# A last stage in which two chunks of rows share their square root, reciprocal and shift

## The chip, the cores and the metric

The kernel runs on one core of a Trainium2 chip. The metric is the device time of one launch in microseconds (us). Before the change three runs took 419.73, 418.01 and 419.73 us, the median being 419.73. Lower is better. Engines are called by the profile's names: PE is TensorE, PEld its weight loads, DVE is VectorE, ACT is ScalarE, POOL is GpSimd and SP is SyncE, which here only issues transfers.

## The reference, cut to what matters

The input x has 64 batches of 128 rows of 128 features. Two blocks follow one another, each added to its input and followed by a layer normalisation of every row:

```python
x = _layernorm(x + gnn_with_lstms(x, adj, ...), axis=-1)      # block 0
x = _layernorm(x + gnn_with_batchnorms(x, adj, ...), axis=-1) # block 1

def _layernorm(x, axis=-1, eps=1e-05):
    m = jnp.mean(x, axis=axis, keepdims=True)
    v = jnp.var(x, axis=axis, keepdims=True)
    return (x - m) / jnp.sqrt(v + eps)
```

Block 1 ends in a batch normalisation over all rows, which is one scale and one shift for each feature. Then come the addition of x and the second layer normalisation. Everything is float32.

## The kernel before, in words

Every engine has one list of instructions, written out by hand in its order, and runs it in that order. Semaphores that only count up connect the lists (`wait_ge(semaphore, value)`). The 64 batches are worked in 16 chunks (`CHUNKS`) of four batches (`NB`). One chunk is a tile of 128 partitions (positions) by four batches by 128 features.

The change lies in the last stage, `third_pass`, which begins when the scale and shift of the last batch normalisation are known. For a chunk c it runs as follows:

- The batch-normalised outputs are scaled and shifted in place: chunks 0 and 1 by DVE and ACT in halves, the others by POOL (`scale_outputs`), two chunks ahead of its other work.
- PE puts x1 of the chunk into one PSUM bank (`kept_rows`, L1009, one matmul of 512 columns against the identity) and adds the outputs, turned, in four transposes (L1029, `mix_made`). It does `kept_rows` three chunks ahead. There are eight banks, so `kept_rows(c)` for c of 8 and more waits until chunk c-8 has been written out of its bank (`wait_ended`). Chunks 14 and 15 (`TAIL`) take their two halves from different banks.
- DVE takes the statistics of the four batches (`ln_stats`, L754, four instructions) and joins them to mean and variance (`ln_aggr`, L760, four instructions, raising `var_out`).
- ACT takes the square root of the four variances plus epsilon (`ln_root`, L766, 128x4, raising `root_out`).
- DVE makes the reciprocal of it (`ln_rstd`, L770, 128x4, raising `rstd_out`).
- POOL negates the mean (L781) and multiplies it by the reciprocal (L787, raising `shift_out`). Both are in `ln_shift`.
- ACT writes the normalised rows as scale times row plus shift, one instruction of 128x128 for each batch (`ln_by_act`, L796, raising `part_a`). It writes the first `end_by_act(c)` batches; DVE writes the rest (L1288, raising `part_b`), without the shift.
- SP stores the chunk (L872). For chunk 15 ACT issues the transfer of the first half itself (L1124), behind its last row, and SP that of the second.

In a "row" below the four batches of a chunk are meant, each written by one instruction. `end_by_act` is 3 for even chunks, 4 for odd ones, 3 for chunk 13 and 2 for chunks 14 and 15, so that ACT writes 52 rows and DVE 12.

The engines run the chunks with offsets: in round j DVE takes the statistics of chunk j-1 (`START`), then the reciprocal of chunk j-2 (`END_DVE`), then joins the statistics of chunk j-1, then writes its rows of chunk j-2. ACT in round j writes the rows of chunk j-3 (`END_ACT`) and then takes the root of chunk j-1. POOL in round j scales chunk j+2 and makes the shift of chunk j-2. So ACT's list before reads root 0, root 1, rows 0, root 2, rows 1, root 3, rows 2 and so on.

The small tiles (`mean_var`, `root`, `rstd`, `neg_mean`, `shift_row`) and the output tiles `normed` exist four times (`RING`); a chunk c uses number c % 4, and a `normed` tile may be written again when its transfer has landed (`stored`).

Of the kernel before, what the change touches and what calls it, by code (L numbers as in the profile page):

```python
# [18 lines left out]
ACT = mybir.ActivationFunctionType  # L19
# [8 lines left out]
NB = 4  # L28
COLS = NB * T
SLOTS = 2  # L30
X_SLOTS = 3
CHUNKS = B // NB
# [47 lines left out]
def need(engine, counter, value):  # L80

    if value > 0:
        engine.wait_ge(counter, value)


def at_chunk(j, stage):

    c = j - stage
    return c if 0 <= c < CHUNKS else None
# [20 lines left out]
def build(nc, x, x_turned, adj, Wg0, Wg1, graph_bias, vectors, Wih, Whh, W1, W2, out):  # L110
    x_v = x
    out_v = out
    with ExitStack() as kept:
# [7 lines left out]
        whole = Space(nc, SB_START, gnn_start - MORE - SB_START)  # L121
# [43 lines left out]
        for x_, space in enumerate((work_a, work_b)):  # L165
# [8 lines left out]
        RING = 4  # L174
        x1 = gnn2.tile("x1", [128, B, D])
# [9 lines left out]
        LATE = CHUNKS - 4  # L185
        agg2 = [hh_piece[c % SLOTS if c < LATE + SLOTS else len(hh_piece) - CHUNKS + c] for c in range(CHUNKS)]
        st = [whole.tile(f"st{k}", [128, NB, 6]) for k in range(RING)]
        mean_var = [whole.tile(f"mean_var{k}", [128, NB, 2]) for k in range(RING)]
        neg_mean, root, rstd, shift_row = (
            [whole.tile(f"{n}{k}", [128, NB, 1]) for k in range(RING)] for n in ("neg_mean", "root", "rstd", "shift_row"))  # L190
        mean = [mean_var[k][:, :, 0:1] for k in range(RING)]
        eps, warm = whole.tile("eps", [128, 1]), whole.tile("warm", [128, 1])
        minus_half = whole.tile("minus_half", [128, NB])
# [337 lines left out]
        EARLY = 4  # L531
# [186 lines left out]
        BY_ACT = range(0, 3)  # L718
# [10 lines left out]
        SECOND_BANK = {TAIL: 0, TAIL + 1: 1}  # L729
        MAIN = NB // 2  # L730
        mix_bank = bank

        def end_by_act(c):

            return 2 if c >= CHUNKS - 2 else 3 if c == CHUNKS - 3 else 3 + c % 2

        def parts_by_dve(c):

# [24 lines left out]
        def ln_root(act, n, k):  # L763

            act.wait_ge(var_out, n + 1)
            nc.scalar.activation(root[k][:, :, 0], mean_var[k][:, :, 1], ACT.Sqrt, bias=eps[:, 0:1]).then_inc(root_out, 1)  # L766
# [26 lines left out]
        def ln_by_act(act, n, k, rows_of, target_of, batches):  # L793
            act.wait_ge(shift_out, n + 1)
            for b in batches:
                last = nc.scalar.activation(target_of(b), rows_of(b), ACT.Identity, bias=shift_row[k][:, b, :],  # L796
                                            scale=rstd[k][:, b, :])
            last.then_inc(part_a, 1)

        def mix_rows(c):  # L800

            def rows(b):
                second = c >= TAIL and b >= MAIN
                return mix_bank[SECOND_BANK[c] if second else c % len(bank)][:, b * D:(b + 1) * D]

            return rows
# [72 lines left out]
        def pool_gnn2(pool):  # L879
            nc.gpsimd.memset(eps[:, :], EPS).then_inc(eps_made, 1)  # L880
            for n in range(3):
                nc.gpsimd.memset(bst[n][:, 6 * JOINED[n]:6 * JOINED[n] + 1], float(JOINED[n] * COLS)).then_inc(counts_made, 1)

            def sum_positions(c, steps):

                here = batches_of(c)
                summed = h_sum[c].rearrange("p b (w s) -> p w s b", s=SKIPS)[:, :, steps, :]
                hi, lo = (h[:, :, here].bitcast(F32).rearrange("p (w s) b -> p w s b", s=SKIPS)[:, :, steps, :] for h in (H_hi, H_lo))
                return nc.gpsimd.tensor_tensor(summed, hi, lo, ALU.add)  # L889

            def sum_unwritten(c):

                step, slot = divmod((c - 4) // 2, SLOTS)
                if c < 4:
                    for y in range(SLOTS):
                        pool.wait_ge(state_out[y], STEPS_BEFORE[LAST - 1])
                elif c % 2 == 0:
                    pool.wait_ge(state_out[slot], STEPS_BEFORE[LAST - 1] + step + 1)
                sum_positions(c, slice(0, SKIPS - 1)).then_inc(unwritten_summed, 1)

            def sum_written(c):
                wait_final_states(pool, c)
                pool.wait_ge(unwritten_summed, c + 1)
                sum_positions(c, slice(SKIPS - 1, SKIPS)).then_inc(hsum_out, 1)

            def normalise(c):
                ln_shift(pool, c, c % RING)
                normalise_rows(c)

            def normalise_rows(c):  # L910
                k = c % RING
                mine = x1[:, c * NB + POOL1.start:c * NB + POOL1.stop, :]
                shape = [128, POOL1.stop - POOL1.start, D]
                nc.gpsimd.tensor_tensor(mine, res[k][:, POOL1, :], mean[k][:, POOL1, :].to_broadcast(shape),
                                        ALU.subtract).then_inc(centred, 1)
                pool.wait_ge(centred, c + 1)
                nc.gpsimd.tensor_tensor(mine, mine, rstd[k][:, POOL1, :].to_broadcast(shape), ALU.mult).then_inc(part_b, 1)

            def third_pass(j):
                if j + SCALED_AHEAD == CHUNKS - 1:  # L920
                    pool.wait_ge(o_out, CHUNKS)
                if j + SCALED_AHEAD < CHUNKS:
                    scale_outputs(nc.gpsimd, j + SCALED_AHEAD, scaled_by_pool)
                c = at_chunk(j, END_DVE)
                if c is not None:
                    ln_shift(pool, CHUNKS + c, c % RING)

            for c in range(CHUNKS):
                sum_unwritten(c)
            for c in range(SUMMED_EARLY):  # L930
                if c == 2:
                    pool.wait_ge(state_out[1], STEPS_BEFORE[LAST] + 1)
                sum_written(c)
            for first in range(0, EARLY, SLOTS):
                for c in range(first, first + SLOTS):
                    early_rstd(pool, c, c % RING)
                    ln_shift(pool, c, c % RING)
                for c in range(first, first + SLOTS):
                    normalise_rows(c)
            for j in range(EARLY + LN_END, CHUNKS + LN_END):  # L940
                if SUMMED_EARLY <= j < CHUNKS:
                    sum_written(j)
                normalise(j - LN_END)
            pool.wait_ge(bn2_done, 1)
            for j in range(CHUNKS + END_DVE):
                third_pass(j)
# [115 lines left out]

        def act_ln_end(act, c):
            k = c % RING
            ln_by_act(act, c, k, lambda b: res[k][:, b, :], lambda b: x1[:, c * NB + b, :], BY_ACT)

        def act_aggregated(act, c):
            k = c % SLOTS
# [3 lines left out]
        def act_gnn2(act):  # L1072
# [36 lines left out]
                                     ACT.Relu, bias=shift[:, h, :], scale=scale[:, h, :]).then_inc(hh_out, 1)  # L1109

            def third_pass(j):
                c = at_chunk(j, END_ACT)
                if c is not None:
                    ring = c % RING
                    if c >= TAIL:
                        need(act, stored[ring], 16 * (c // RING))
                    elif end_by_act(c) < NB:
                        act.wait_ge(part_b, CHUNKS + parts_by_dve(c))
                    else:
                        need(act, stored[ring], 16 * (c // RING))  # L1120
                    ln_by_act(act, CHUNKS + c, ring, mix_rows(c), lambda b: normed[ring][:, b, :], range(end_by_act(c)))
                    if c == CHUNKS - 1:
                        act.wait_ge(part_a, CHUNKS + c + 1)
                        act.dma_start(out_v[:, c * NB:c * NB + MAIN, :], normed[ring][:, 0:MAIN, :]).then_inc(stored[ring], 16)  # L1124
                c = at_chunk(j, START)
                if c is not None:
                    ln_root(act, CHUNKS + c, c % RING)

            act_aggregated(act, 1)
            act_ln_end(act, EARLY - 1)  # L1130
# [80 lines left out]
        def dve_gnn2(dve, begun):  # L1211
# [60 lines left out]
            def third_pass(j):  # L1272

                start, end = at_chunk(j, START), at_chunk(j, END_DVE)
                if start is not None:
                    k = start % RING
                    dve.wait_ge(mix_made, start + 1)
                    ln_stats(st[k], mix_rows(start))
                if end is not None:
                    ln_rstd(dve, CHUNKS + end, end % RING)  # L1280
                if start is not None:
                    ln_aggr(dve, CHUNKS + start, start % RING)
                if end is not None and end_by_act(end) < NB:
                    e = end % RING
                    need(dve, stored[e], 16 * (end // RING))
                    dve.wait_ge(rstd_out, CHUNKS + end + 1 - EARLY)
                    for b in range(end_by_act(end), NB):
                        last = nc.vector.tensor_scalar(normed[e][:, b, :], mix_rows(end)(b), mean[e][:, b, 0:1], rstd[e][:, b, 0:1],  # L1288
                                                       ALU.subtract, ALU.mult)
                    last.then_inc(part_b, 1)  # L1290
# [91 lines left out]
```

## Time and profile before

| what | us |
|---|---|
| three runs, median | 419.73 (418.01 to 419.73) |
| the profiled execution, its own time | 418.02 |
| its span, first to last instruction | 415.8 |
| busy in the span: PE | 403.2 |
| busy in the span: DVE | 351.6 |
| busy in the span: ACT | 296.4 |
| busy in the span: POOL | 95.9 |

All times below are from one profiled execution and count from the start of its span. A row of a timeline gives the start, the duration, the engine, the line of the kernel, the operation, the tile written and the tiles read, and how many such instructions followed one another without another in between; what stands in square brackets is the time that the engine sat idle before it and what ended that. Instructions of ACT and DVE overlap: the next one starts before the recorded end of the one before it, so that a duration is longer than the step from start to start. A row of the chain of waits is one link of the chain that ended last.

### The profile page before, as it was taken

To read this page: it belongs to the slowest core of one execution; us is meant where nothing else is said; L and a number is where in the kernel's file an instruction comes from. 1 tells how busy PE (TensorE), PEld (TensorE's weight loads), DVE (VectorE), ACT (ScalarE), POOL (GpSimd) and SP (SyncE) were. 2 spreads that over 40 slices of the span, in tenths; PEclk is the share of its full clock that TensorE was granted. 3 is DMA by queue.
4 is the path that set the end of the run, shared out by engine and by line. 5 is a ranking of instruction groups with operands and counts; after the bars stand their busy time and mean duration, and the time that the engine had idled before them with its cause. 6 is when DMAs were issued, how large, how long until landed. Compare 5 with 4: busy or idle time off the path is not lost.

```text
span 415.8 us, 6076 instructions
## 1 busy us (share of the span) xinstructions
PE 403.2 (97%) x2023; PEld 320.4 (77%) x2023; DVE 351.6 (85%) x789; ACT 296.4 (71%) x545; POOL 95.9 (23%) x186
## 2 busy tenths in 40 slices
PE   8999999999999999999999999999999998999991
PEld 8999999987878889999999778878876665344561
DVE  2689998899978779778776999879888999898996
ACT  2566666678668668586676566664789999897597
POOL 2655010000000000000000554441662553000582
PEclk9999999999999999999999999999999999999998
DMA  6433110000100000000000000001102230000045
GB/s 194 150 102 101 53 32 21 2 0 2 50 0 2 0 1 2 0 2 0 1 2 0 0 2 0 2 2 50 52 0 76 78 87 17 0 0 0 27 178 203
DMA packets 9038, 15.48 MB, mean 37 GB/s; under 512 B 1200, under 2 KB 2736, under 8 KB 9008
## 3 DMA queue, kind: packets, MB, share of 16 engines
q1 hardware_dynamic: 7488, 12.41, 9.4%
q0 software_dynamic: 656, 2.10, 1.4%
q10 hardware_dynamic: 864, 0.59, 0.5%
q8 instruction: 16, 0.26, 0.3%
q14 instruction: 14, 0.11, 0.1%
HBM read 10.90 MB, written 4.19 MB: 36 GB/s over the span
## 4 chain that ended last, share of the span: by engine, by line
PE 77%; DVE 11%; ACT 9%; issue 1%; DMA 1%; ACTq 0%; DVEq 0%; POOL 0%; POOLq 0%
PE bank L561 10%; PE bank L563 10%; PE bank L562 10%; PE bank L573 6%; PE bank L575 6%; PE bank L574 6%; PE bank L1005 5%; PE bank L337 3%; ACT normed L796 3%; PE bank L346 3%; PE bank L329 3%; PE bank L361 3%; PE bank L321 3%; DVE st L754 3%; PE bank L322 3%; PE bank L323 3%
## 5 line engine op out<-in xcount | busy, mean ns | idle before, releaser
L615 ACT ACTIVATE gate<-bank,gate_bias 128x512 f32<-128x512 f32 (+1 forms) x182 | 114.6, 668 | 47.9 <-PE bank L575 47.9
L889 POOL TENSOR_TENSOR x<-H_hi,H_lo 128x384 f32<-128x384 f32 (+1 forms) x32 | 29.1, 932 | 201.2 <-DVE H_lo L681 185.4
L561 PE MATMUL bank<-H_hi,w_hi 128*128 128x512 f32 (+1 forms) x182 | 71.0, 390 | 0.7 <-DVE H_lo L681 0.7
L563 PE MATMUL bank<-H_hi,w_lo 128*128 128x512 f32 (+1 forms) x182 | 70.5, 388 | 0.0
L562 PE MATMUL bank<-H_lo,w_hi 128*128 128x512 f32 (+1 forms) x182 | 70.5, 387 | 0.0
L573 PE MATMUL bank<-state_hi,w_hi 128*128 128x512 f32 (+1 forms) x128 | 49.1, 383 | 0.0
L575 PE MATMUL bank<-state_hi,w_lo 128*128 128x512 f32 (+1 forms) x128 | 48.8, 381 | 0.0
L574 PE MATMUL bank<-state_lo,w_hi 128*128 128x512 f32 (+1 forms) x128 | 48.7, 380 | 0.0
L621 ACT ACTIVATE cell_tanh<-cell 128x512 f32<-128x512 f32 (+1 forms) x50 | 30.5, 611 | 20.0 <-DVE cell L659 19.0
L649 DVE TENSOR_TENSOR cell_in<-gate,gate 128x512 f32<-128x512 f32 (+1 forms) x32 | 22.0, 689 | 26.7 <-ACT gate L615 26.6
L393 ACT ACTIVATE p_gate<-bank,gate_bias 128x512 f32<-128x512 f32 x48 | 32.3, 689 | 15.2 <-PE bank L323 15.0
L561 PEld LDWEIGHTS bank<-H_hi,w_hi 128*128 128x128 f32 x182 | 34.2, 188 | 7.6 <-DVE H_lo L681 1.2
L563 PEld LDWEIGHTS bank<-H_hi,w_lo 128*128 128x128 f32 x182 | 34.2, 188 | 6.8
L562 PEld LDWEIGHTS bank<-H_lo,w_hi 128*128 128x128 f32 x182 | 34.2, 188 | 6.4
L666 DVE TENSOR_TENSOR state<-gate,cell_tanh 128x512 f32<-128x512 f32 (+1 forms) x50 | 34.3, 686 | 2.3 <-ACT cell_tanh L621 2.1
L462 DVE TENSOR_TENSOR z<-bank,bias_all 128x512 f32<-128x512 f32 x32 | 21.8, 683 | 10.1 <-PE bank L361 9.7
L573 PEld LDWEIGHTS bank<-state_hi,w_hi 128*128 128x128 f32 x128 | 24.0, 188 | 4.3 <-DVE state_lo L681 0.4
L965 PE MATMUL bank<-hh,w1T 128*128 128x512 f32 x56 | 26.9, 600 | 0.4 <-ACT hh L1070 0.3
L575 PEld LDWEIGHTS bank<-state_hi,w_lo 128*128 128x128 f32 x128 | 24.0, 188 | 4.0
L574 PEld LDWEIGHTS bank<-state_lo,w_hi 128*128 128x128 f32 x128 | 24.0, 188 | 4.0
L681 DVE TENSOR_TENSOR state_lo<-state,state_hi 128x512 fp32r<-128x512 f32 (+1 forms) x32 | 24.1, 754 | 1.1
L656 DVE TENSOR_TENSOR cell<-gate,cell 128x512 f32<-128x512 f32 (+1 forms) x32 | 24.1, 754 | 0.0
(124 smaller groups left out, 828.2 us busy)
## 6 DMA issues: line engine op xcount, KB each, us to landing
xr<-in_x_dram SPq DMA_DIRECT2D x16, 256.0 KB, 2.7
out_dram<-normed SPq DMA_DIRECT2D x15, 256.0 KB, 2.0
xs<-in_x_turned_dram SPq DMA_DIRECT2D x14, 256.0 KB, 2.7
w_nat<-in_Wih_dram POOLq DMA_DIRECT2D x4, 256.0 KB, 3.1
w_nat<-in_Whh_dram POOLq DMA_DIRECT2D x3, 256.0 KB, 3.1
xs<-in_x_turned_dram ACTq DMA_DIRECT2D x2, 128.0 KB, 3.4
xs<-in_x_turned_dram SPq DMA_DIRECT2D x2, 128.0 KB, 3.6
wg<-in_Wg_dram SPq DMA_DIRECT2D x2, 64.0 KB, 3.2
```

The source lines that it names most:

```text
L393: nc.scalar.activation(p1_gate[lstm % SLOTS][g][:, :], gate_bank[g][:, :], FUNCS[g], bias=gate_bias[:, g:g + 1]).then_inc(p1_gates_out, 1)
L561: nc.tensor.matmul(ps, w_hi[p - 1][0][:, g, :], in_hi, start=True, stop=False)
L562: nc.tensor.matmul(ps, w_hi[p - 1][0][:, g, :], in_lo, start=False, stop=False)
L563: last = nc.tensor.matmul(ps, w_lo[p - 1][0][:, g, :], in_hi, start=False, stop=step == 0)
L573: nc.tensor.matmul(ps, w_hi[p - 1][1][:, g, :], state_hi[x][:, 0:n], start=False, stop=False)
L574: nc.tensor.matmul(ps, w_hi[p - 1][1][:, g, :], state_lo[x][:, 0:n], start=False, stop=False)
L575: nc.tensor.matmul(ps, w_lo[p - 1][1][:, g, :], state_hi[x][:, 0:n], start=False, stop=True).then_inc(gates_made[x], 1)
L615: nc.scalar.activation(gate[x][g][:, 0:n], gate_bank_of(x, g)[:, 0:n], FUNCS[g], bias=gate_bias[:, j:j + 1]).then_inc(gates_out[x], 1)
L621: nc.scalar.activation(cell_tanh[x][:, 0:n], cell[x][:, 0:n], ACT.Tanh).then_inc(tanh_out[x], 1)
L666: nc.vector.tensor_tensor(state[x][:, 0:n], gate[x][O][:, 0:n], cell_tanh[x][:, 0:n], ALU.mult).then_inc(state_made[x], 1)
L889: return nc.gpsimd.tensor_tensor(summed, hi, lo, ALU.add)
L965: nc.tensor.matmul(hid_bank[k][h][:, :], w1T[:, h, :], agg2[c], start=True, stop=True).then_inc(hid_made, 1)
```

## The change

The small tiles of the four ring places are put side by side in one tile each, so that one instruction can cover two chunks. Chunks 2 to 13 (`PAIRED`) form six pairs (2 and 3, 4 and 5, up to 12 and 13). For a pair one root, one reciprocal, one negation and one product are issued, each over eight values in a partition. The instructions stand where the odd chunk c of the pair had its own: the reciprocal in DVE's round c+2, the shift in POOL's round c+2. ACT's root of a pair stands in round c+1, in which ACT writes the rows of chunk c-2: after the first two of these rows, with the rest behind it. The counters rise by two for a pair. `end_by_act` also changes: chunk 0 stays at 3 rows and chunk 1 at 4, chunks 2 to 13 have 4 for even and 3 for odd ones, chunks 14 and 15 stay at 2. ACT writes 53 rows then and DVE 11.

ACT's list after it reads: root 0, root 1, rows 0 (three), two rows of 1, root of 2 and 3, two rows of 1, four rows of 2, two rows of 3, root of 4 and 5, one row of 3, four rows of 4, and so on to one row of 11, four rows of 12, root 14, three rows of 13, root 15, two rows of 14, two rows of 15.

```diff
-        mean_var = [whole.tile(f"mean_var{k}", [128, NB, 2]) for k in range(RING)]
-        neg_mean, root, rstd, shift_row = (
-            [whole.tile(f"{n}{k}", [128, NB, 1]) for k in range(RING)] for n in ("neg_mean", "root", "rstd", "shift_row"))
+        mean_var_ring = whole.tile("mean_var", [128, RING * NB, 2])
+        rings = [whole.tile(n, [128, RING * NB, 1]) for n in ("neg_mean", "root", "rstd", "shift_row")]
+        neg_mean_ring, root_ring, rstd_ring, shift_ring = rings
+        mean_var = [mean_var_ring[:, k * NB:(k + 1) * NB, :] for k in range(RING)]
+        neg_mean, root, rstd, shift_row = ([ring[:, k * NB:(k + 1) * NB, :] for k in range(RING)] for ring in rings)
...
+        PAIRED = range(SLOTS, CHUNKS - 2)
 
         def end_by_act(c):
 
-            return 2 if c >= CHUNKS - 2 else 3 if c == CHUNKS - 3 else 3 + c % 2
+            return 2 if c >= CHUNKS - 2 else NB - (c % 2 if c in PAIRED else 1 - c % 2)
...
+        def pair_root(act, c):
+            here = ring_pair(c)
+            act.wait_ge(var_out, CHUNKS + c + 1)
+            nc.scalar.activation(root_ring[:, here, 0], mean_var_ring[:, here, 1], ACT.Sqrt, bias=eps[:, 0:1]).then_inc(root_out, 2)
+
+        def pair_rstd(dve, c):
+            here = ring_pair(c)
+            dve.wait_ge(root_out, CHUNKS + c + 1 - EARLY)
+            nc.vector.reciprocal(rstd_ring[:, here, 0], root_ring[:, here, 0]).then_inc(rstd_out, 2)
+
+        def pair_shift(pool, c):
+            here = ring_pair(c)
+            pool.wait_ge(var_out, CHUNKS + c + 1)
+            nc.gpsimd.tensor_scalar(neg_mean_ring[:, here, 0], mean_var_ring[:, here, 0], -1.0, None, ALU.mult).then_inc(neg_out, 2)
+            pool.wait_ge(neg_out, CHUNKS + c + 1)
+            pool.wait_ge(rstd_out, CHUNKS + c + 1 - EARLY)
+            nc.gpsimd.tensor_tensor(shift_ring[:, here, 0], neg_mean_ring[:, here, 0], rstd_ring[:, here, 0], ALU.mult).then_inc(shift_out, 2)
...
@@ POOL, third_pass
                 c = at_chunk(j, END_DVE)
-                if c is not None:
+                if c in PAIRED:
+                    if c % 2 > 0:
+                        pair_shift(pool, c)
+                elif c is not None:
                     ln_shift(pool, CHUNKS + c, c % RING)
...
@@ ACT, third_pass
-                c = at_chunk(j, END_ACT)
+                c, start = at_chunk(j, END_ACT), at_chunk(j, START)
                 if c is not None:
                     ring = c % RING
-                    if c >= TAIL:
+                    if c >= TAIL or end_by_act(c) == NB:
                         need(act, stored[ring], 16 * (c // RING))
-                    elif end_by_act(c) < NB:
+                    else:
                         act.wait_ge(part_b, CHUNKS + parts_by_dve(c))
-                    else:
-                        need(act, stored[ring], 16 * (c // RING))
-                    ln_by_act(act, CHUNKS + c, ring, mix_rows(c), lambda b: normed[ring][:, b, :], range(end_by_act(c)))
+                    first = NB // 2 if start in PAIRED and start % 2 > 0 else 0
+                    if first > 0:
+                        ln_by_act(act, CHUNKS + c, ring, mix_rows(c), lambda b: normed[ring][:, b, :], range(first))
+                        pair_root(act, start)
+                    ln_by_act(act, CHUNKS + c, ring, mix_rows(c), lambda b: normed[ring][:, b, :], range(first, end_by_act(c))).then_inc(part_a, 1)
...
-                c = at_chunk(j, START)
-                if c is not None:
-                    ln_root(act, CHUNKS + c, c % RING)
+                if start is not None and start not in PAIRED:
+                    ln_root(act, CHUNKS + start, start % RING)
...
@@ DVE, third_pass
-                if end is not None:
+                if end in PAIRED:
+                    if end % 2 > 0:
+                        pair_rstd(dve, end)
+                elif end is not None:
                     ln_rstd(dve, CHUNKS + end, end % RING)
```

`ring_pair(c)` is the slice of the ring that holds chunks c-1 and c. `ln_by_act` returns its last instruction instead of raising `part_a` itself, and its callers raise it.

## Rows read from the trace of the kernel before

**Rows 1.** Chain of waits, last stage: start us, us, engine and what.
```profile
393.41 0.30 ACT root L766
...
412.41 0.05 issue
412.46 0.80 ACT normed L796 x2
```

**Rows 2.** Busy time of ACT over two of five stretches of two chunks.
```profile
core 0: us, ACT busy (x), PEclk, DMA share, GB/s
394.97:397.74 2.77, 2.77 (x10) 1.00 0.46 173
...
406.06:408.83 2.77, 2.77 (x10) 1.00 0.50 185
```

**Rows 3.** Timeline of ACT, last stage: start us, us, operation.
```profile
390.61 0.30 ACT L766 ACTIVATE root<-mean_var,eps 128x4 f32<-128x4 f32 x1 [1.41 <-DVE mean_var L760]
...
394.99 0.30 ACT L766 ACTIVATE root<-mean_var,eps 128x4 f32<-128x4 f32 x1
395.17 1.16 ACT L796 ACTIVATE normed<-bank,shift_row,rstd 128x128 f32<-128x128 f32 x3
396.20 0.32 ACT L766 ACTIVATE root<-mean_var,eps 128x4 f32<-128x4 f32 x1
...
403.30 0.41 ACT L766 ACTIVATE root<-mean_var,eps 128x4 f32<-128x4 f32 x1
...
411.35 0.45 ACT L766 ACTIVATE root<-mean_var,eps 128x4 f32<-128x4 f32 x1
...
413.29 0.36 ACTq L1124 DMA_DIRECT2D out_dram<-normed  x1
```

**Rows 4.** Timeline of DVE, last stage.
```profile
389.27 0.89 DVE L754 BATCH_NORM_STATS2 st<-bank 128x6 f32<-128x128 f32 x4
390.19 0.38 DVE L760 BATCH_NORM_AGGREGATE mean_var<-st 128x2 f32<-128x6 f32 x4
390.57 0.89 DVE L754 BATCH_NORM_STATS2 st<-bank 128x6 f32<-128x128 f32 x4
391.38 0.16 DVE L770 RECIPROCAL rstd<-root 128x4 f32<-128x4 f32 x1
...
392.08 0.88 DVE L754 BATCH_NORM_STATS2 st<-bank 128x6 f32<-128x128 f32 x4
...
393.30 0.86 DVE L754 BATCH_NORM_STATS2 st<-bank 128x6 f32<-128x128 f32 x4
...
394.49 0.38 DVE L1288 TENSOR_SCALAR normed<-bank,mean_var,rstd 128x128 f32<-128x128 f32 x1
394.78 0.88 DVE L754 BATCH_NORM_STATS2 st<-bank 128x6 f32<-128x128 f32 x4
...
403.75 0.18 DVE L770 RECIPROCAL rstd<-root 128x4 f32<-128x4 f32 x1
```

**Rows 5.** Timeline of POOL, last stage.
```profile
393.19 0.20 POOL L787 TENSOR_TENSOR shift_row<-neg_mean,rstd 128x4 f32<-128x4 f32 x1 [0.37 <-DVE rstd L770]
...
404.07 0.20 POOL L787 TENSOR_TENSOR shift_row<-neg_mean,rstd 128x4 f32<-128x4 f32 x1 [0.44 <-DVE rstd L770]
...
412.16 0.20 POOL L787 TENSOR_TENSOR shift_row<-neg_mean,rstd 128x4 f32<-128x4 f32 x1 [0.54 <-DVE rstd L770]
```

**Rows 6.** Timeline of PE, last stage.
```profile
393.82 0.60 PE L1029 MATMUL bank<-ident,hid 128*128 128x128 f32 x4
...
395.12 0.60 PE L1029 MATMUL bank<-ident,hid 128*128 128x128 f32 x4
...
406.39 0.70 PE L1009 MATMUL bank<-x,ident 128*128 128x256 f32 x2 [0.71 <-ACT normed L796]
406.93 1.04 PE L1029 MATMUL bank<-ident,hid 128*128 128x128 f32 x8
```

**Rows 7.** The page's list of DMA issues: KB each, us to landing.
```profile
out_dram<-normed SPq DMA_DIRECT2D x15, 256.0 KB, 2.0
```

More of the change, by code:

```diff
@@ L797, in ln_by_act, with ring_pair @@
                                             scale=rstd[k][:, b, :])
-            last.then_inc(part_a, 1)
+            return last
+        def ring_pair(c):
+            return slice((c - 1) % RING * NB, ((c - 1) % RING + 2) * NB)
+        def pair_root(act, c):
[13 more added lines that the diff above has]
+            nc.gpsimd.tensor_tensor(shift_ring[:, here, 0], neg_mean_ring[:, here, 0], rstd_ring[:, here, 0], ALU.mult).then_inc(shift_out, 2)
         def mix_rows(c):
@@ L1064, in act_ln_end @@
             k = c % RING
-            ln_by_act(act, c, k, lambda b: res[k][:, b, :], lambda b: x1[:, c * NB + b, :], BY_ACT)
+            ln_by_act(act, c, k, lambda b: res[k][:, b, :], lambda b: x1[:, c * NB + b, :], BY_ACT).then_inc(part_a, 1)
         def act_aggregated(act, c):
```

## The prediction

> **What bounds the kernel now.** I read the chain of waits first, from its end. Only the last stage is touched, and there the chain enters ACT at 393.41 us and stays on it until the last rows, 412.46 to 413.26; almost everything between is rows (L796) and roots (L766) [rows 1]. The table of stretches says the same: cut into five stretches of two chunks, ACT is busy for the whole 2.77 us of each, at a granted PE clock of 1.00 [rows 2]. So two chunks cost 2.77 us now. The timeline of ACT splits it: the step from a root to the next row is 0.18 us (394.99 to 395.17), three rows take 1.03 us (395.17 to 396.20), that is 0.343 a row [rows 3]. Seven rows and two roots: 7 x 0.343 + 2 x 0.185 = 2.77.
>
> DVE is close behind. From statistics to statistics it needs 1.22 us in a round in which it writes no row (392.08 to 393.30) and 1.48 in one with a row (393.30 to 394.78), 2.70 for two chunks [rows 4]. PE needs 1.30 us a chunk (393.82 to 395.12), 2.60 for two [rows 6].
>
> After ACT's last row come its transfer, issued at 413.29 [rows 3], and 2.5 us to the end of the span at 415.8. The change leaves both alone.
>
> The question for this change is what ACT does between a root and the first row that needs it. Root, reciprocal on DVE, product on POOL and row are a chain over three engines. Before, root c is followed by the rows of c-1 and by root c+1 before the rows of c come: three or four rows and two root steps, 1.4 to 1.7 us, stand in front.
>
> **The price of that chain.** Where nothing waits it is made of three parts.
> - Root to reciprocal: a root that finds ACT idle takes 0.30 us (390.61) [rows 3]; late in the stage a root takes 0.41 (403.30) to 0.45 (411.35), as the records grow while ACT is full. The reciprocal of chunk 9 starts at 403.75, which is 0.04 behind the end of its root [rows 3, 4]. I take 0.35 (the lower figure, a little growth and the hand-over); ends 0.33 and 0.50.
> - Reciprocal to product: 403.75 to 404.07, 0.32 [rows 4, 5]. POOL negates earlier, so that only the product is behind the reciprocal.
> - Product to row: 412.16 [rows 5] to the row at 412.46 [rows 1], 0.30; lower end 0.24, the 0.20 of the product and a hand-over of 0.04.
>
> Together 0.97 us, with ends of 0.88 and 1.11 (the chain of chunk 15 itself, 411.35 to 412.46).
>
> **The change part by part.**
>
> *Roots of ACT.* Six of sixteen go. At 0.185 each that is 1.11 us less. A root of eight values instead of four is taken at the same price: seven rows of 128 values each step by 0.343, so four values more are worth hundredths at most.
>
> *Row of ACT.* 53 instead of 52, as chunk 12 has four: 0.34 us more. ACT's list is then 0.77 us shorter, if it never waits.
>
> *Reciprocals of DVE.* Six go, and nothing comes back. The joining of the statistics waits for their last write: without a reciprocal between them it starts 0.92 us after the first statistics (389.27 to 390.19). With one between them it starts at the same distance: a round without a row is 1.22, of which the four joinings are 0.30. The reciprocal stands in time that was empty [rows 4]. DVE's pace stays 2.70 for two chunks; the one row less (0.29, from 394.49 to 394.78) is late in the stage. If that cover were not there, it would be six times about 0.1.
>
> *POOL.* Six negations and six products fewer, on an engine with time to spare. Its scalings run two chunks ahead, two of PE's steps of 1.30 [rows 6], and a pair's shift now waits once where there were two waits. I cost this at nothing; the first 0.7 us of a late scaling would fall into PE's idle time before 406.39 [rows 6].
>
> *First pair.* ACT's rows of 1 begin after the product of chunk 1 (393.19 + 0.20) [rows 5], at about 393.42. Two of them end their steps at 394.11. Then the root of 2 and 3 waits for the variance of chunk 3: statistics at 393.30, + 0.92 to the joining, + 0.42 to a root (390.19 to 390.61) [rows 3, 4] = 394.64. This wait of 0.53 is new: before, root 3 came at 394.99, behind four rows, when the variance was there. The reciprocal of the pair stands on DVE behind the statistics of 4 (394.22 + 0.30 = 394.52, + 0.81 as from 390.57 to 391.38 [rows 4]), so at 395.33; product 395.64; rows of 2 at 395.94.
>
> *Every later pair.* ACT has four rows of the even chunk, two of the odd one, then the next root: 6 x 0.343 = 2.06 us. Behind this root only **one** row remains before the rows that need it: 0.185 + 0.343 = 0.53 us of cover for a chain of 0.97. ACT stands idle for 0.44 in each pair, and a pair costs 2.06 + 0.97 = 3.03 us where it cost 2.77. That is a closed circle: no engine is full in it. The reciprocal on DVE comes as soon as the root is there, since 2.70 is less than 3.03, so DVE is held for 0.3 a pair and no longer sets the pace.
>
> Roots therefore at 395.94 + 2.06 = 398.00 (4 and 5), and after four circles of 3.03 at 410.12 (12 and 13). Rows of 12 at + 0.97 = 411.09; four rows, root 14 at 412.46; three rows (0.185 + 1.03), root 15 at 413.68; two rows of 14; rows of 15 when their shift is there, 413.68 + 0.97 = 414.65 (their place in the list is free at 414.55). Last rows + 0.80 [rows 1] = 415.45. Before it was 413.26: **2.2 us later**.
>
> *What is late with it.* PE may refill a bank only when its chunk is out. Its last such wait is for rows 9 and ends at 406.39; from there it takes 1.6 us to have chunks 14 and 15 complete (406.93 + 1.04) [rows 6]. After the change rows 9 end about 407.75, chunk 14 is complete near 408.9, and DVE comes to it near 409.3, as it is held by the circle. So this stays hidden by 0.4. A store lands in about 2.0 us [rows 7], and four output tiles in turn leave a microsecond more than that.
>
> On these figures the profiled execution goes from 418.02 to 420.2. The median of the runs shown is 1.7 us above that execution; with the same step it is 421.9.
>
> The row above gives 0.343 us for a row's step, the price that enters the circle. The Trainium skill (ScalarE: Activation LUTs, section What ACT_TABLE_LOAD costs) prices an ACTIVATE at about 186 ns + 0.833 ns an element, 93 ns more for every pointer operand, less 93 ns of overlap: an estimate of 0.386 for such a row. By it a pair would go from 3.07 to 3.29, and the loss would be some 0.2 us smaller than by the trace; the trace decides here.
>
> **The rivals.**
>
> *The chain is hidden; ACT stays full.* Had the reciprocal and product come within 0.53 us of the root, ACT would be bound by 7 x 0.343 + 0.185 = 2.59 and DVE by 2.70. DVE then sets the pace: statistics of 4 at 394.52, of 14 at 394.52 + 5 x 2.70 = 408.02, of 15 at 409.50 where they are at 410.02 now: 0.5 us faster, 419.2. For it speaks that ACT really is full now and loses 0.77 us of work. Against it: no sum of rows brings the chain under 0.88. It would decide from a cover of some 0.9 us, two rows more behind the root than there are. 12 in 100.
>
> *PE becomes late as well.* The circle leaves PE idle for longer between chunks. If the granted clock then fell from 2.4 to 1.2 GHz near the end, the 1.6 us of the last two chunks would be 3.2, chunk 14 complete near 410.0, and the statistics of 14, behind which the last pair's reciprocal stands on DVE, 0.7 late: 2.9 us slower, 422.6. For it: PE sat idle for 0.71 us before 406.39 already [rows 6], and would for longer. Against it: the granted clock is 1.00 to 408.83 in spite of that [rows 2], and 0.4 us of slack comes first. 10 in 100.
>
> *The circle is there but smaller.* With every part at its lower end (0.88) a pair costs 2.94: 1.7 us slower, 421.4; at the upper ends (1.11) it is 3.0 slower, 422.7. These are the ends of the forecast itself, and it has 78 in 100.
>
> **How the numbers follow.** The forecast is 421.9 us. Its own ends on the median are 421.4 and 422.7. The three runs before lie 1.7 us apart, which is as much as the effect, and an execution like the profiled one would give 420.2; so the range goes down to 419.3, which takes in that case and comes within 0.1 of the first rival, and up to 423.0, which holds the PE case. What can be told from no change in this kernel is about 0.5%, 2.1 us, and the forecast is 0.52%: it lies on that line. Slower by more than 0.5% has 0.50: 0.42 from the forecast's 78, 0.08 from the PE case. Within 0.5% has 0.47: 0.36 and 0.02 from the same two and 0.09 of the first rival. Faster by over 0.5% has the remaining 0.03; it would need more than the 0.77 us that ACT's list loses.
>
> **What would show it.** In the trace of the changed kernel ACT should be idle six times for about 0.45 us in front of the rows of 2, 4, 6, 8, 10 and 12, ended by POOL's product, and once for 0.5 in front of the first pair's root. Roots of pairs should be 3.03 us apart. DVE's idle time should be in front of the reciprocals, ended by ACT's root. Roots of eight values should still step by 0.19. The prediction is wrong if the roots of the pairs are 2.7 apart (then DVE sets the pace and the chain is hidden), or if PE's transposes of 14 release DVE's statistics.

## The result

The changed kernel takes 421.13 us (median of 8 runs, 420.78 to 422.95); the kernel before, in 8 runs beside it, 418.32 (417.81 to 419.73). The ratio is 1.0074, with a 95% interval of 1.0057 to 1.0090: slower by about 3 us, clear of no change. The median of 8 runs before lies 1.4 us under that of the 3 runs from which I started.

The runs of either kernel fall at two levels 1.5 to 2 us apart, of which the lower is 418.2 us before and 421.0 after, and of the two profiled executions that of the changed kernel (422.82 us) is of the upper level, that of the kernel before (418.02) of the lower. The last stage of the former begins 2.00 us later (first statistics at 391.27, shown below, against 389.27) [rows 4]; where this is lost stands at the end of this document. I compare the **length of the stage**, from the first statistics to ACT's own transfer at its end: 24.02 us before (389.27 to 413.29) [rows 3, 4], 26.89 after (391.27 to 418.16). The difference of 2.87 us I take for the effect of the change; 418.2 and 421.0 are 2.8 apart.

### The profile page after: what moved, and what is told of

Its sections match the earlier page's. It is cut to its first block, busy times and chain, and to the rows that moved or that the text cites. A ratio compares the mean times of both kernels' runs of the same rounds, so it can differ in the third digit from the quotient of the medians.

```text
span 420.7 us, 6063 instructions
## 1 busy us (share of the span) xinstructions
PE 405.6 (96%) x2023; PEld 322.2 (77%) x2023; DVE 350.6 (83%) x782; ACT 296.4 (70%) x540; POOL 94.5 (22%) x174
## 4 chain that ended last, share of the span: by engine, by line
PE 76%; DVE 11%; ACT 8%; issue 2%; DMA 1%; POOL 0%; ACTq 0%; DVEq 0%; POOLq 0%
PE bank L563 10%; PE bank L565 10%; PE bank L564 10%; PE bank L575 6%; PE bank L577 6%; PE bank L576 6%; PE bank L1033 5%; PE bank L348 4%; PE bank L363 3%; PE bank L339 3%; PE bank L331 3%; DVE st L757 3%; ACT normed L799 3%; PE bank L323 3%; PE bank L324 3%; PE bank L325 3%
```

## The profile after

The timeline of ACT of the changed kernel, in the same columns as before; the square brackets hold the idle time before an operation and what ended it:

```profile
396.67 0.30 ACT L810 ACTIVATE root<-mean_var,eps 128x8 f32<-128x8 f32 x1 [0.43 <-DVE mean_var L763]
...
397.87 2.21 ACT L799 ACTIVATE normed<-bank,shift_row,rstd 128x128 f32<-128x128 f32 x6 [0.20 <-POOL shift_row L823]
399.94 0.33 ACT L810 ACTIVATE root<-mean_var,eps 128x8 f32<-128x8 f32 x1
400.13 0.49 ACT L799 ACTIVATE normed<-bank,shift_row,rstd 128x128 f32<-128x128 f32 x1
401.05 2.21 ACT L799 ACTIVATE normed<-bank,shift_row,rstd 128x128 f32<-128x128 f32 x6 [0.43 <-POOL shift_row L823]
403.12 0.32 ACT L810 ACTIVATE root<-mean_var,eps 128x8 f32<-128x8 f32 x1
...
416.53 1.60 ACT L799 ACTIVATE normed<-bank,shift_row,rstd 128x128 f32<-128x128 f32 x4
418.16 0.36 ACTq L1154 DMA_DIRECT2D out_dram<-normed  x1
```

Roots of pairs are 3.18 us apart (399.94 to 403.12), and between the one row behind a root and the next rows ACT sits idle for 0.43 us, ended by POOL's product. This idle time was not there before [rows 3]. A root of eight values takes 0.33 us and steps to the next row in 0.19, as one of four. The idle time counts from the end of a record. By steps more is lost: seven rows and a root step through 7 x 0.343 + 0.19 = 2.59 us, and the circle takes 3.17, so 0.58 is lost to waiting; the last row's record outlasts its step by 0.15 (0.49 against 0.343), which hides that much. The busy time of ACT over the first of four such circles (start and end, us, busy us and instructions, granted clock of PE, DMA share, GB/s):

```profile
core 0: us, ACT busy (x), PEclk, DMA share, GB/s
399.94:403.12 3.18, 2.75 (x10) 1.00 0.44 165
```

ACT, which had no idle time in two chunks of 2.77 us [rows 2], is busy for 2.75 of 3.18 (2.74 of 3.17 in the three circles behind it). The granted clock of PE is at its upper level, 2.4 GHz, in all four. The waits of the stage, who waited for whom, with the total in us, their count and the longest:

```profile
ACT normed L799 <- POOL shift_row L823: 2.3, 6, 0.4
DVE rstd L815 <- ACT root L810: 2.1, 5, 0.4
...
ACT root L810 <- DVE mean_var L763: 0.4, 1, 0.4
```

Six times ACT waits for POOL's product, five times DVE for a pair's root, once ACT for the variance of chunk 3: the list that was forecast, except that the first of the six waits is of 0.20 us and not of 0.45 (the row at 397.87 above). One circle in the chain of waits of the changed kernel (start, us, engine and what; DVEq and the like are an engine's queue, "issue" is time with no cause in the profile):

```profile
403.25 0.20 ACT root L810
403.45 0.03 issue
403.48 0.02 DVEq L814
403.50 0.04 issue
403.54 0.21 DVE rstd L815
403.75 0.02 issue
403.78 0.04 POOLq L822
403.82 0.10 issue
403.92 0.21 POOL shift_row L823
404.13 0.02 issue
404.15 0.02 ACTq L797
404.17 0.05 issue
404.22 0.13 ACT normed L799
```

From the root's start (its record is at 403.12) to the reciprocal at 403.54 are 0.42 us, to the product at 403.92 a further 0.38, to the row at 404.22 a further 0.30: 1.10 us. The timeline of DVE in the changed kernel, three pieces of it:

```profile
391.27 0.89 DVE L757 BATCH_NORM_STATS2 st<-bank 128x6 f32<-128x128 f32 x4
...
395.31 0.86 DVE L757 BATCH_NORM_STATS2 st<-bank 128x6 f32<-128x128 f32 x4
396.20 0.38 DVE L763 BATCH_NORM_AGGREGATE mean_var<-st 128x2 f32<-128x6 f32 x4
...
411.76 0.86 DVE L757 BATCH_NORM_STATS2 st<-bank 128x6 f32<-128x128 f32 x4
```

For chunk 3 no reciprocal stands between statistics and joining now, and the joining starts 0.89 us after them (395.31 to 396.20). Before, one stood between, and the statistics were at 393.30 [rows 4] and the joining here:

```profile
394.19 0.38 DVE L760 BATCH_NORM_AGGREGATE mean_var<-st 128x2 f32<-128x6 f32 x4
```

That is 0.89 too: the reciprocals that went gave DVE nothing. The last transposes in the timeline of PE of the changed kernel:

```profile
410.72 1.04 PE L1057 MATMUL bank<-ident,hid 128*128 128x128 f32 x8
```

The eight are those of chunks 14 and 15; chunk 14 is complete halfway, about 411.3, and DVE comes to it at 411.76 (its statistics in the fence above).

## The experiments

The stage lengths below are from the profiled execution of each kernel, from its first statistics of the stage to the issue of ACT's own transfer, and each length stands on one execution. The ratios beside them are of the runs. The kernel before, in the runs beside these, had medians of 418.12 (first four) and 418.42 us (last four).

| kernel | rows behind the root | counters raised by | roots of pairs apart, us | stage, us | over before | ratio (95%) |
|---|---|---|---|---|---|---|
| before | single | 1 | (2.77 for two chunks) | 24.02 | | |
| changed | 1 | 2 | 3.17 | 26.89 | 2.87 | 1.0074 (1.0057 to 1.0090) |
| root_first3 | 0 | 2 | 3.51 | 28.57 | 4.55 | 1.0116 (1.0091 to 1.0142) |
| root_first1 | 2 | 2 | 2.82 | 25.12 | 1.10 | 1.0027 (1.0010 to 1.0044) |
| root_first0 | 3 | 2 | 2.70 | 24.69 | 0.67 | 1.0028 (1.0012 to 1.0043) |
| count_by_one | 1 | 1 | 3.07 | 26.34 | 2.32 | 1.0046 (1.0031 to 1.0060) |
| first1_by_one | 2 | 1 | 2.72 to 2.83 | 24.72 | 0.70 | 1.0018 (1.0001 to 1.0034) |
| late_pairs | 2 | 1 | 2.72 | 24.61 | 0.59 | 1.0010 (0.9995 to 1.0024) |
| rows_only | single | 1 | | 24.41 | 0.39 | 1.0013 (0.9998 to 1.0027) |
| before_by_two | single | 2 | | 24.30 | 0.28 | 1.0005 (0.9990 to 1.0021) |

**Where the root stands.** Three kernels change how many of the odd chunk's rows stand ahead of the pair's root. First, one row instead of two (root_first1):

```diff
-                    first = NB // 2 if start in PAIRED and start % 2 > 0 else 0
+                    first = 1 if start in PAIRED and start % 2 > 0 else 0
```

> The root of a pair stands behind the first of the three odd rows instead of the second, so that two rows follow it. Theory (a closed circle: chain of 1.10 us from root to row, plus the rows that stand behind the chain): five rows instead of six are in the circle, roots of pairs 2.81 us apart instead of 3.17, ACT idle 0.09 to 0.1 a pair; five circles give 1.7 us back, time near 419.4, about 1.1 over the kernel before. Rival (the loss is ACT's extra row and a dearer root of eight values): nothing changes, 421.1.

Measured: 419.09 us, roots 2.82 apart, 1.8 us of the stage back. The busy time of ACT in one circle of this kernel, in the columns of the stretches above:

```profile
403.30:406.11 2.81, 2.73 (x9) 1.00 0.50 187
```

The work in it is what it was in the changed kernel (2.74), and the circle is shorter by one row's step. By steps 0.23 is still lost to waiting (2.82 less 2.59), which the records hide but for 0.08.

Second, all rows ahead of the root (root_first3):

```diff
-                    first = NB // 2 if start in PAIRED and start % 2 > 0 else 0
+                    first = 0
                     if first > 0:
...
+                if start in PAIRED and start % 2 > 0:
+                    pair_root(act, start)
```

> The root of a pair stands behind all rows of the odd chunk, so that no row follows it. Theory (closed circle): seven rows are in it, roots 3.50 us apart, ACT idle 0.78 a pair; 1.7 us slower than the changed kernel, near 422.8. Rival (DVE or PE sets the pace after the change): 421.1, as ACT's list is as long as before.

Measured: 422.61 us, roots 3.51 apart, 1.7 us more of the stage than in the changed kernel. The timeline of ACT in this kernel:

```profile
402.92 2.55 ACT L799 ACTIVATE normed<-bank,shift_row,rstd 128x128 f32<-128x128 f32 x7 [0.78 <-POOL shift_row L823]
```

The idle time is 0.78 where it was 0.43: the one row that no longer covers the chain, 0.35. Third, no row ahead of the root (root_first0):

```diff
-                    first = NB // 2 if start in PAIRED and start % 2 > 0 else 0
+                    pair = start in PAIRED and start % 2 > 0
+                    first = 1 if start == SLOTS + 1 else 0
                     if first > 0:
                         ln_by_act(... range(first))
+                    if pair:
                         pair_root(act, start)
```

> The root of a pair stands ahead of the three odd rows (for the first pair behind one row of chunk 1). Theory: the chain of 1.10 us is covered by three rows and the root's step, 1.21 us; the circle is open and DVE sets the pace, 2.70 us a pair, the root waiting for the variance of its odd chunk instead. All the rows behind the last root are then late: I expect 0.5 us over the kernel before, near 418.8. Rival A (the roots that went are a gain once the chain is covered): 0.5 under the kernel before, 417.8. Rival B (chain was not the cause): 421.1.

Measured: 418.90 us, roots 2.70 apart, the stage 0.67 over before (0.5 was expected). Two roots in its timeline of ACT:

```profile
402.10 0.30 ACT L810 ACTIVATE root<-mean_var,eps 128x8 f32<-128x8 f32 x1
...
404.80 0.30 ACT L810 ACTIVATE root<-mean_var,eps 128x8 f32<-128x8 f32 x1
```

And the busy time of DVE between these two roots, in the columns of the stretches above:

```profile
402.10:404.80 2.70, 2.67 (x20) 1.00 0.51 188
```

ACT waits no more for the product, and DVE is busy for 2.67 of 2.70 us: it sets the pace, and the chain is hidden behind three rows. From three rows behind the root to none the pair costs 2.70, 2.82, 3.17 and 3.51: a step of 0.35 for a row once the chain is bare, and a floor at DVE's pace. A chain of 1.10 us and the rows in front of the root (2.07 for six, 401.05 to 403.12 after) give 2.82, 3.17 and 3.51: this is the closed circle, and no other reading that I had gives these numbers. A gain from the six roots did not appear even here.

**The hand-overs.** The forecast had 0.97 us for the chain and the trace shows 1.10. Within the same trace the single chunk 14 was quicker from one engine to the next, so I suspected the raise of the counters by two (count_by_one):

```diff
-            nc.scalar.activation(root_ring[:, here, 0], ...).then_inc(root_out, 2)
+            nc.scalar.activation(root_ring[:, here, 0], ...).then_inc(root_out, 1)
```

The same was done for `rstd_out`, `neg_out` and `shift_out`, and the waits count each pair once.

> Each instruction of a pair raises its counter by one instead of two, with the numbers waited for changed to match; nothing else differs. In the trace of the changed kernel the reciprocal of a pair starts 0.10 us behind the end of its root and the product 0.38 behind the reciprocal's start, where the single chunk 14 in the same trace has 0.34 from root to reciprocal against 0.42, and 0.33 against 0.38. Theory (the raise by two is what costs the 0.13): circle of 3.04, 0.7 us faster than the changed kernel, near 420.4. Rival (eight values, or an engine that has stood idle): 3.17 as before, 421.1.

Measured: 420.23 us, circle of 3.07 where 3.04 was expected, the stage 0.55 us shorter than the changed kernel's where 0.7 was. One circle of its chain of waits, for comparison with the one above:

```profile
404.10 0.20 ACT root L813
404.29 0.02 issue
404.32 0.22 DVE rstd L818
404.53 0.02 issue
404.56 0.02 POOLq L825
404.57 0.10 issue
404.67 0.21 POOL shift_row L826
```

Between root and reciprocal one link of issue (0.02) stands where there were three, with DVE's queue among them (0.09 together); between reciprocal and product 0.14 where there were 0.16. The root's record is at 403.96, so root to reciprocal is 0.36 instead of 0.42, reciprocal to product 0.35 instead of 0.38; the product to the row stays at 0.30. The 0.35 is still 0.02 or 0.03 more than the single chunks 14 and 15 have in the same trace, so that this much does not come from the raise. To tell the raise from the eight values, the kernel before with only the raise changed (before_by_two):

```diff
-            nc.scalar.activation(root[k][:, :, 0], ...).then_inc(root_out, 1)
+            nc.scalar.activation(root[k][:, :, 0], ...).then_inc(root_out, inc(n))
```

`inc(n)` is 2 in the last stage and 1 ahead of it; `rstd_out`, `neg_out` and `shift_out` are raised alike, and the waits count double.

> The kernel before with one edit: in the last stage root, reciprocal, negation and shift of each chunk raise their counters by two, and twice the number is waited for; the instructions stay at four values. Theory (the raise by two costs a hand-over 0.06 from ACT and 0.03 from DVE): from chunk 8 on the reciprocal starts 0.10 behind the end of its root instead of 0.03, the product 0.35 to 0.36 behind the reciprocal instead of 0.33; ACT has 1.4 us of other work there, so the time rises by 0.1 at most apart from the last chunk, 418.1 to 418.3. Rival (it was the eight values): 0.03 and 0.33 as before.

Measured: 418.52 us; the mechanism as expected, the size not. A root in the timeline of ACT of this kernel:

```profile
403.81 0.42 ACT L772 ACTIVATE root<-mean_var,eps 128x4 f32<-128x4 f32 x1
```

Its reciprocal, in the timeline of DVE:

```profile
404.33 0.18 DVE L776 RECIPROCAL rstd<-root 128x4 f32<-128x4 f32 x1
```

And its product, in that of POOL:

```profile
404.69 0.20 POOL L793 TENSOR_TENSOR shift_row<-neg_mean,rstd 128x4 f32<-128x4 f32 x1 [0.41 <-DVE rstd L776]
```

With four values the reciprocal starts 0.10 behind the end of its root (403.81 + 0.42 to 404.33), where it was 0.04 [rows 3, 4], and the product 0.36 behind the reciprocal, where it was 0.32. So it is the raise, and not the eight values. I had given it 0.1 us at most, apart from the last chunk, and the stage grew by 0.28. The pace of two chunks is 2.77 as before. Roots 3, 7 and 13 all stand about 0.15 later in the stage than before, so that is lost on the first chunks and not again; the other 0.14 is lost between the roots of 14 and 15: DVE comes to the statistics of 15 later by 0.26, and root 15 waits for its variance. In the time of the runs (1.0005) this is not to be told from nothing.

Whose raise it is, the roots tell that wait for a joining, which raises its counter by one in every kernel. The first joining and the first root of before_by_two, whose root raises by two:

```profile
390.54 0.38 DVE L760 BATCH_NORM_AGGREGATE mean_var<-st 128x2 f32<-128x6 f32 x4
...
391.02 0.30 ACT L772 ACTIVATE root<-mean_var,eps 128x4 f32<-128x4 f32 x1 [1.47 <-DVE mean_var L760]
```

And the joining of chunk 3 and the first pair's root in count_by_one, whose root raises by one:

```profile
394.10 0.38 DVE L766 BATCH_NORM_AGGREGATE mean_var<-st 128x2 f32<-128x6 f32 x4
...
394.51 0.30 ACT L813 ACTIVATE root<-mean_var,eps 128x8 f32<-128x8 f32 x1 [0.37 <-DVE mean_var L766]
```

From the start of the joining to the root are 0.48 us with a raise by two on four values, 0.41 with a raise by one on eight. The changed kernel (by two, eight values) has 0.47 (396.20 to 396.67), the kernel before (by one, four values) 0.42 (390.19 to 390.61) [rows 3, 4]. The row, which waits for a product raised by two and itself raises nothing, loses nothing. So the 0.06 us belong to a waiting instruction that itself raises by two, and not to the raise that it waits for.

**The division of rows** (rows_only), the kernel before with one line of the change:

```diff
-            return 2 if c >= CHUNKS - 2 else 3 if c == CHUNKS - 3 else 3 + c % 2
+            return 2 if c >= CHUNKS - 2 else NB - (c % 2 if c >= SLOTS else 1 - c % 2)
```

> The kernel before with the changed division of rows alone (ACT 53 rows, DVE 11; single roots, reciprocals and shifts). Theory: ACT is full, one row more is 0.34 us, less what ACT idled near the end: 0.1 to 0.35 over the kernel before, near 418.4. Rival (the division of rows carries a good part of the loss of 2.8): 419 or more.

Measured: 418.70 us, the stage 0.39 longer. The 53rd row costs its full 0.34 and a little more, as ACT stays full to the end. The runs alone, at 1.0013, do not tell this from nothing; the 0.39 is read from the stage of one execution. The rival had the division carry a good part of the 2.87, and it carries 0.39.

**Both repairs, and fewer pairs.** Root behind the first row and counters raised by one (first1_by_one, the two diffs above together):

> Both changes at once: the root of a pair behind the first odd row, and counters raised by one. Theory: the circle of five rows (1.72 us) and a chain of 1.00 is 2.72 us, at DVE's own pace of 2.70; 0.5 us faster than with the raise by two, near 418.6, and still 0.3 to 0.5 over the kernel before, as ACT waits some 0.8 us for the variance of chunk 3 and has 13 rows left after the last pair's root. Rival (the six roots that went must show once the chain is covered): under the kernel before, 417.6.

Measured: 418.98 us; the stage is 0.40 shorter than root_first1's and 0.70 over before, where 0.5 and 0.3 to 0.5 were expected. Then the same with pairs only from chunk 4 on (late_pairs), the counts and the rows of chunks 2 and 3 following:

```diff
-        PAIRED = range(SLOTS, CHUNKS - 2)
+        PAIRED = range(2 * SLOTS, CHUNKS - 2)
```

> As the one before, but chunks 2 and 3 are left single, so that five pairs are left (4 and 5 up to 12 and 13). Theory: ACT, full until then, now waits 0.76 us for the variance of chunk 5 where it waited for that of chunk 3, and then goes at DVE's pace; 0.2 to 0.3 faster than with six pairs, near 418.3, the same as the kernel before. Rival (most of what is left of the loss is the first pair's wait): 417.8, faster than the kernel before by 0.3 or more.

Measured: 418.98 us, the stage 0.59 over before, and only 0.11 shorter than with six pairs where 0.2 to 0.3 was expected. The wait of the first pair has only moved, as the timeline of ACT in this kernel shows:

```profile
395.54 1.51 ACT L802 ACTIVATE normed<-bank,shift_row,rstd 128x128 f32<-128x128 f32 x4
397.67 0.30 ACT L813 ACTIVATE root<-mean_var,eps 128x8 f32<-128x8 f32 x1 [0.61 <-DVE mean_var L766]
```

ACT, full to 397.05, waits 0.61 us for the variance of the second chunk of its pair, then goes at 2.72 a pair. This is the circle of five rows and a chain of 1.00 (1.72 + 1.00), and it lies so near DVE's 2.70 that this trace does not tell the two apart. No version here is faster than the kernel before; by its runs (1.0010, 0.9995 to 1.0024) late_pairs is not to be told from it. Why the six roots never come back as a gain: a pair's root must wait for the variance of its second chunk, so ACT cannot start it before DVE is there, and DVE's work for two chunks, 2.70, is as large as before. That this is the reason is argued from the paces and was not shown by a run with a faster DVE.

## Why the prediction was right, and where it missed

- *ACT bounds the stage, 2.77 for two chunks; DVE has 2.70.* Right; root_first0 shows DVE's pace as the next floor.
- *First pair.* ACT was to wait 0.53 us for the variance of chunk 3 and start the root at 394.64. It waits 0.43 by the record and starts at 396.67, which is 394.67 without the 2.00 of the later start. The rows of 2 follow at 395.87 (forecast 395.94), the root of 4 and 5 at 397.94 (398.00). Up to there the sum holds to a tenth, though the wait in front of the rows of 2, forecast at about 0.45, is of 0.20 by the record.
- *Every later pair.* Mechanism right: one row and a root's step as cover for a chain over DVE and POOL, DVE waiting for the root. The size of the chain was wrong: 0.97 forecast, 1.10 measured. The recorded idle time of 0.43 agrees with the 0.44 that I gave, but by accident: mine was meant by steps, and by steps it is 0.58. Two terms carry the difference: root to reciprocal 0.35, measured 0.42; reciprocal to product 0.32, measured 0.38. Both were read from rows of single chunks whose counters rise by one; the diff showed a raise by two and I gave it no price. It makes 0.10 of the 0.13 (the circle of count_by_one is 3.07). Product to row was right (0.30). The lower ends of the parts add up to 0.89, not 0.88, which changes nothing. Four circles put the root of 12 and 13 at 410.63 instead of 410.12, and the last circle adds the rest: the end of the last row is 0.7 us later than forecast. Forecast 2.2 us, measured 2.87; it lies within the 1.7 to 3.0 from the ends of the chain.
- *Roots, reciprocals, negations that go.* The root of eight values at the price of four: right. Nothing from DVE's reciprocals: right.
- *Row of ACT.* 0.34 forecast, 0.39 in rows_only.
- *PE.* Hidden by 0.4 at chunk 14: measured 0.4 to 0.5. The rival with a clock that falls did not come; the granted clock stays at its upper level in the circles, and no transposes of 14 release DVE's statistics.
- *The rival "the chain is hidden"* was set to decide from about 0.9 us of cover. With 0.88 (two rows, root_first1) the chain of 1.10 is still bare by 0.22, with 1.22 it is hidden. But the gain of 0.5 that I gave to this case is not borne out: root_first0, the nearest to it, is 0.67 over before. There ACT waits for DVE and has 14 rows and two roots left after the last pair's root, where the kernel before has ten rows and two roots left after root 13. I had moved the pace of DVE and not followed ACT's list to its end.
- *The absolute number.* 421.9 against 421.13 looks nearer than it is: the median from which I started was 1.4 us above that of 8 runs, and the step was 0.7 us too small. The two offset each other in part. On the ratio the forecast was 1.0052 and the measurement 1.0074. Slower by over 0.5% had 0.50, and that came.

On the price of a row the trace stood against the Trainium skill (ScalarE: Activation LUTs, What ACT_TABLE_LOAD costs), whose figures for an ACTIVATE give an estimate of 0.386 us for such a row. It steps by 0.34 in the changed kernel as well, and the differences of 0.35 a row between the three positions of the root say the same.

## What to carry to other kernels

Merging small operations of two chunks makes the earlier chunk wait for the later one's input, and it takes away the instructions that covered the chain. Before merging, write down the chain from the merged operation to its first user (here 1.1 us over three engines) and count what stands behind it in the same queue (here 0.53). An engine that is full can become slower by losing work. Moving the merged operation forward by one instruction repaired 1.8 of the 2.9 us here, at one line of code, and by two 2.2.

## What was not expected of the hardware

**A waiting instruction that raises a counter by two starts later than one that raises it by one.** The reciprocal, which raises by two, starts 0.10 us behind the end of its root instead of 0.04. A root that raises by two starts 0.06 or 0.07 later behind a joining that raises by one. The product comes 0.03 or 0.04 later, and the row, which raises nothing, not at all. In the chain of waits of the changed kernel the wait of the reciprocal is a piece of its own (DVEq L814, the line of its `wait_ge`), which that of count_by_one does not have. Why it becomes one, no run here shows. The Trainium skill (Trainium Kernel Development and Optimization, Key Constraints) says that compute semaphores must be incremented by 1. The changed kernel runs with raises by two, and the traces show what they cost: 0.10 us in a circle of three hand-overs, and in all 0.55 us of the stage.

**The records of ACT grow while it is full.** Roots take 0.30 us at the stage's start, 0.41 in its middle and 0.45 near its end in the kernel before [rows 3], with the same step between starts. In the changed kernel, where ACT rests once a pair, they stay at 0.31 to 0.33. What grows, the traces do not show.

**Eight matmuls at twice the time.** The 2.00 us by which the last stage of the changed kernel begins later are lost in the first microseconds of the launch. The timeline of PE there in the kernel before:

```profile
6.11 1.16 PE L361 MATMUL bank<-wg,xs 128*128 128x128 f32 x8 [0.40 <-DMA xs<-in_x_turned_dram]
```

And in the changed kernel:

```profile
6.36 2.08 PE L363 MATMUL bank<-wg,xs 128*128 128x128 f32 x8 [0.69 <-DMA xs<-in_x_turned_dram]
```

After a wait for the first inputs, eight matmuls of the same form take 1.16 us in the one and 2.08 in the other. The first write of ACT that waits for PE, in the timeline of ACT before:

```profile
8.19 0.60 ACT L404 ACTIVATE h<-bank 128x512 f32<-128x512 f32 x1 [3.60 <-PE bank L346]
```

And after:

```profile
10.18 0.60 ACT L406 ACTIVATE h<-bank 128x512 f32<-128x512 f32 x1 [5.59 <-PE bank L348]
```

It comes 1.99 us later, so the whole delay is there by then. The same doubling stands in the traces of root_first0 and first1_by_one, whose last stages begin at 391.25 and 391.00, and in none of the other six, where they begin at 389.18 to 389.64. The granted clock reads 1.00 in both kernels, its upper level of 2.4 GHz, so that the rows do not show what doubled the time. It makes up about 2.0 us of a comparison of two single executions, which is why the stage was compared by its length.
